# A two-layer attention and expert network on one core: the masked layer's maxima wait for the high parts of a head's operands alone

## The chip, the cores and the metric

The kernel runs on one core of a Trainium2 chip, as one launch. The metric is the device time in microseconds (us) from start to end of that launch; the median of three runs is shown with the lowest and the highest. One more execution is taken with the hardware profiler on; every duration below comes from that execution.

## The reference

The input `x` has 4 batches of 1024 tokens with 128 features. Four blocks follow each other, each added to its input. Three of them hold attention with 16 heads of width 8; in the second attention layer a token sees only itself and earlier tokens (the mask), and every head has 32 further shared features with a rotation by position.

```python
x = x + _L0_attn_ref(_layernorm(x), ...)   # a state-space block
x = x + _L0_ffn_ref(_layernorm(x), ...)    # attention (layer 0), then 8 experts
x = x + _L1_attn_ref(_layernorm(x), ...)   # masked attention with rotation (layer 1)
x = x + _L1_ffn_ref(_layernorm(x), ...)    # attention (layer 2), then 8 experts
# the masked layer:
scores = einsum('bqhd,bkhd->bhqk', q, k) + einsum('bqr,bkr->bqk', q_rope, k_rope)[:, None]
scores = where(causal, -inf, scores / sqrt(40))
w = softmax(scores);  attn = einsum('bhqk,bkhd->bqhd', w, v)
```

The results are compared in float32, so queries and keys are held as sums of three bfloat16 parts each (high, middle, low). High by high, high by middle and middle by high give a good estimate of a score; high by low, low by high and middle by middle bring the rest.

## The kernel before, in words

One program holds all layers. A planner (`order_of_work`) walks through the work once, in Python, and writes out one list of steps; each of the five engines then issues its own instructions in the order of that list, and semaphores tie the engines together. The planner goes by a table of estimated costs; the waits are not among them.

Attention of a layer is done head by head, 64 heads (4 batches of 16), two heads (a pair) at a time. A head passes through these stages:

- **fetch** (the DMA queue of SP, `sync`): the parts of the head's queries and keys, which lie in DRAM, are loaded into one of the layer's slots of the tile `RK`. In the masked layer there are 6 slots, so three pairs fit. The slot of head u is u mod 6, and it is loaded again as soon as the last score tile of the pair that held it before is done on TensorE.
- **maxima** (PE, `maximum`, L978, eight of them a head, one for each 128 queries): the estimate of the scores from the three larger products of parts, whose row maximum DVE takes (L1429). These maxima run some 26 half steps (about 1.6 pairs) ahead of the scores of the same head.
- **cut and send** (POOL L1667 to L1673, PE L1085, ACT, SP L1840): the maxima are cut into bfloat16 parts and loaded as three more rows of the slot.
- **scores** (PE, `main`, L953, L954, and L956 for the mask): one matmul for the three larger products and one for the three smaller ones, added up in a PSUM bank, 28 tiles a pair. ACT takes the exponentials into `PB` (L1252), and PE multiplies these by the values (L1098, `av`).

PE issues maxima of one pair, scores of an earlier one and `av` mixed with each other, and beside them the "side work" of other batches (projections, experts). In the masked layer a slot has four column blocks of 1024 bfloat16 numbers: blocks 0 and 1 hold the parts of queries and keys for the larger products (the "high" half), which maxima and scores read; blocks 2 and 3 hold those for the smaller ones (the "low" half), which only the scores read. A fetch of the masked layer is written for k = 0 (blocks 0 and 1) and then for k = 2 (blocks 2 and 3). Each half is a DMA of the head's own parts (96 KB, `qk_parts`, L1785) and, where the head's place in its batch is below 6, a DMA of the rotated parts that all heads share (384 KB, `rqk_parts`, L1787). For later heads of a batch the shared parts already lie in the slot. So a fetch is 960 KB for heads 0 to 5, 16 to 21, 32 to 37 and 48 to 53, and 192 KB for the others. At a slot's first use a constant `fill` is loaded as well.

All DMAs of a fetch add to one semaphore of the slot, `slot_sem`. The first maximum of a head waits until all of them have landed (L972, `f["total"]`). The scores of that head come later in PE's order, so they need no wait of their own for the fetch.

Of the kernel before, what the change touches and what calls it, by code (L numbers as in the profile page):

```python
# [16 lines left out]
H, HD = 16, 8  # L17
# [164 lines left out]
def order_of_work():  # L182
    P = Order()
# [325 lines left out]
    for h in range(-LEAD, len(halves)):  # L509
        n = sevenths // 7  # L510
# [5 lines left out]
    def fetch():  # L516
        L, u = to_fetch[0]
        ly = LAYERS[L]
        if u % H == 0:
            finish(("qkv", L, u // H))  # L520
        before = user_before(L, u)
        if before is not None:
            lb = LAYERS[before[0]]
            before = main_bank[before[0], lb.n2 * (before[1] // 2 + 1) - 1]
        n = (4 if u % H < ly.slots else 2) if ly.causal else 1
        n += u < ly.slots
        P.do("fetch", L, u, before=before, total=P.count(("slot", ly.slot(u)), 16 * n),
             zero=P.count("zero", 1) if ly.causal and u >= ly.slots else 0)
        to_fetch.pop(0)

# [104 lines left out]
    for h in range(-LEAD, len(halves)):  # L635
# [3 lines left out]
        if h >= 0:  # L639
            L, t = halves[h]  # L640
# [37 lines left out]
M0, E0, M1 = 96, 104, 61  # L678


def build(nc, ins, out):
    P = order_of_work()
    steps, step_of = P.steps, P.step_of
    with ExitStack() as ctx:
# [3 lines left out]
        def sem(name):  # L688
            return ctx.enter_context(nc.semaphore(name))
# [43 lines left out]
        QKD = nc.dram_tensor("qk_parts", (B, 6, 128, 2, 1024), BF16, kind="Internal").ap()  # L733
        RQKD = nc.dram_tensor("rqk_parts", (B, 6, 32, 2, 1024), BF16, kind="Internal").ap()
# [9 lines left out]
                                          "w_l2", "gb", "idx", "rope", "tri", "rk")}  # L744
        parts_sem = [[sem("parts%d_%d" % (b, s)) for s in range(2)] for b in range(B)]
        slot_sem = [sem("slot%d" % s) for s in range(16)]
        sent_sem = [sem("sent%d" % s) for s in range(4)]
        scattered = [sem("scattered%d" % b) for b in range(B)]
        collected = [sem("collected%d" % b) for b in range(B)]
# [54 lines left out]
        def operands(L, u, k, r0, r1):  # L804

            s, r = LAYERS[L].slot(u), 0
            o = 2048 * s + 512 * k
            if not LAYERS[L].causal:
                o, r = 4096 + 1024 * (s // 2), 64 * (s % 2)
            return RK[r + r0:r + r1, o:o + 1024].bitcast(BF16)  # L810
# [114 lines left out]
        def tensor(e):  # L925
            g = Gate(e)
# [14 lines left out]
            def main(L, t, use):  # L941

                ly, (k, n) = LAYERS[L], use
                kt, hh, qh, c0 = ly.mains[t % ly.n2]
                u = 2 * (t // ly.n2) + hh
                ks, diag = slice(128 * kt, 128 * kt + 128), ly.causal and kt in ly.tiles_of[qh]
                if kt == 0:
                    g.wait_ge(sent_sem[u % 4], step_of["send", L, u].more["total"])
                g.wait_ge(bank_free[k], n - 1)
                if ly.causal:  # L950
                    for first, (o, q0, q2) in enumerate(pieces(qh, c0, bank[k], slot(L, u, 0), slot(L, u, 2))):
                        mask = diag and not first
                        e.matmul(o, slot(L, u, 1)[:, ks], q0, start=True, stop=False)  # L953
                        p = e.matmul(o, slot(L, u, 3)[:, ks], q2, start=False, stop=not mask)  # L954
                        if mask:
                            p = e.matmul(bank[k][:, c0:c0 + 128], identb[:, :], maskb[:, 0:128], start=False, stop=True)  # L956
                else:
                    p = e.matmul(bank[k][:, :], slot(L, u, 1, 0, 64)[:, ks], slot(L, u, 0, 0, 64)[:, 512 * qh:512 * qh + 512],  # L958
                                 start=True, stop=True)
                p.then_inc(bank_full[k], 1)  # L960
# [22 lines left out]
            for s in steps:  # L983
                kind, a = s.kind, s.a
                if kind == "turned":
                    site, b, i = a
# [10 lines left out]
                    for j in range(4):  # L997
                        p = e.transpose(bank[k][:, 128 * j:128 * j + 128], src[:, 4 * i + j, :], identf[:, :])
                    p.then_inc(bank_full[k], 1)
                elif kind == "ssm_w":  # L1000
# [3 lines left out]
                    for i, rep in enumerate((a_rep, b_rep)):  # L1004
                        for c in range(2):
                            p = e.matmul(bank[k0][:, 32 * i:32 * i + 32], w_in[:, c, :], rep[:, c, 0:32], start=(c == 0), stop=(c == 1))
                    p.then_inc(bank_full[k0], 1)
                    g.wait_ge(bank_free[k1], n1 - 1)
                    for c in range(2):
                        p = e.matmul(bank[k1][:, 0:128], c_rep[:, c, :], wo_t[:, c, :], start=(c == 0), stop=(c == 1))  # L1010
                    p.then_inc(bank_full[k1], 1)
                    g.wait_ge(bank_free[k2], n2 - 1)
                    for i, rep in enumerate((a_rep, b_rep)):
                        for c in range(2):
                            p = e.matmul(bank[k2][:, i:i + 1], rep[:, c, :], cols[:, 2 + c:3 + c], start=(c == 0), stop=(c == 1))
                    p.then_inc(bank_full[k2], 1)
                elif kind == "ssm":
                    taken(g, step_of["ssm_w",].banks[0:1])
                    for i in range(2):
                        for hf in range(2):  # L1020
                            k, n = s.banks[2 * i + hf]
                            g.wait_ge(bank_free[k], n - 1)
                            for b in range(B):
                                taken(g, step_of["turned", "s2", b, hf].banks)
                                p = e.matmul(bank[k][32 * b:32 * b + 32, :], gsb[:, 32 * i:32 * i + 32],
                                             ZS[:, 1024 * b + 512 * hf:1024 * b + 512 * hf + 512], start=True, stop=True)
                            p.then_inc(bank_full[k], 1)
                elif kind == "ssm_out":
                    b, = a
                    g.wait_ge(ssm_scan, 1)  # L1030
                    taken(g, step_of["ssm_w",].banks[1:2])
                    for i, (k, n) in enumerate(s.banks):
                        g.wait_ge(bank_free[k], n - 1)
                        for j in range(4):
                            t = 4 * i + j
                            p = e.matmul(bank[k][:, 128 * j:128 * j + 128], sv[32 * b:32 * b + 32, 128 * t:128 * t + 128],
                                         h4[32 * b:32 * b + 32, :], start=True, stop=True)
# [6 lines left out]
                elif kind == "qk":  # L1044
                    L, b, c, which = a
# [7 lines left out]
                elif kind == "rope":  # L1053
                    L, b, c, i = a
# [4 lines left out]
                elif kind == "v":  # L1059
                    L, b, c = a  # L1060
                    (k, n), = s.banks
                    g.wait_ge(bank_free[k], n - 1)
                    for j in range(4):
                        p = e.matmul(bank[k][:, 128 * j:128 * j + 128], turned_cols(4 * c + j),
                                     W_QKV[L][2], start=True, stop=True)
# [13 lines left out]
                elif kind == "send":  # L1079
                    L, u = a  # L1080
# [5 lines left out]
                elif kind == "av":  # L1086
                    L, q = a
                    ly = LAYERS[L]
# [6 lines left out]
                    for t in range(4 * q, 4 * q + 4):  # L1095
                        kt, hh, qh, c0 = ly.mains[t % ly.n2]
                        h, j = 2 * (pr % 8) + hh, 2 * hh + qh
                        p = e.matmul(bank[k][32 * j:32 * j + 32, c0:512], VP[:, 8 * (pr // 8) + kt, 9 * h:9 * h + 32],  # L1098
                                     prob(L, t)[:, c0:512], start=(kt == 0), stop=(kt == (ly.tiles_of[qh][-1] if ly.causal else 7)))
                    p.then_inc(av_done if s.more["done"] else bank_full[k], 1)  # L1100
                elif kind == "proj":
                    site, b, c = a
# [5 lines left out]
                    for j in range(4):  # L1108
                        t = 4 * (c % 2) + j
                        p = e.matmul(bank[k][:, 128 * j:128 * j + 128], heads_of(b)[:, 128 * t:128 * t + 128], wo, start=True, stop=True)  # L1110
                    p.then_inc(bank_full[k], 1)
                elif kind == "logits":
                    M, b = a
# [5 lines left out]
                    for j in range(8):  # L1119
                        p = e.matmul(bank[k][:, wd * j:wd * j + wd], turned_cols(8 * b + j), (WT, W2)[M][:, 512:512 + wd],  # L1120
                                     start=True, stop=True)
                    p.then_inc(bank_full[k], 1)
                elif kind == "rank":
                    M, b = a
# [9 lines left out]
                elif kind == "xturn":  # L1134
                    M, b, q = a
# [4 lines left out]
                    for j in range(GROUP):  # L1140
                        p = e.transpose(bank[k][:, 128 * j:128 * j + 128], XSB[:, x["slot"], 128 * j:128 * j + 128], identf[:, :])
                    p.then_inc(bank_full[k], 1)
                elif kind == "up":
                    M, b, j = a
# [5 lines left out]
                    for f in range((2, 4)[M]):  # L1150
                        p = e.matmul(bank[k][:, 128 * f:128 * f + 128], expert(w)[0][:, 128 * f:128 * f + 128],  # L1151
                                     sorted_t(M, b, j), start=True, stop=True)
                    p.then_inc(bank_full[k], 1)
                elif kind == "down":
                    M, b, j = a
# [4 lines left out]
                    for f in range(nf):  # L1160
                        p = e.matmul(bank[k][:, 0:128], HT[:, s.n % HTN, 128 * f:128 * f + 128], expert(w)[1][:, 128 * f:128 * f + 128],  # L1161
                                     start=(f == 0), stop=(f == nf - 1))
# [573 lines left out]
        def sync(e):  # L1736
            g = Gate(e)
            n_out = 0
            for s in steps:
# [12 lines left out]
                elif kind == "xload":  # L1752
                    M, b, q = a
                    k, r = s.more["slot"], 128 * GROUP * q
# [5 lines left out]
                elif kind == "ystore":  # L1760
                    M, b, q = a
                    k, r = step_of["xload", M, b, q].more["slot"], 128 * GROUP * q
# [4 lines left out]
                elif kind == "fetch":  # L1767
                    L, u = a
                    ly = LAYERS[L]
                    t, b, h = ly.slot(u), u // H, u % H  # L1770
                    rows = slice(8 * h, 8 * h + 8)
# [8 lines left out]
                    if ly.causal:  # L1780
                        if u < ly.slots:
                            e.dma_start(RK[M0:E0, 2048 * t:2048 * t + 2048].bitcast(BF16), ins["fill"]).then_inc(slot_sem[t], 16)
                        for k in (0, 2):
                            m = slice(3 * k // 2, 3 * k // 2 + 3)
                            e.dma_start(operands(L, u, k, E0, 128), QKD[b, m, rows].rearrange("m p o c -> m p (o c)")).then_inc(slot_sem[t], 16)  # L1785
                            if h < ly.slots:
                                e.dma_start(operands(L, u, k, 0, 96), RQKD[b, m].rearrange("m p o c -> m p (o c)")).then_inc(slot_sem[t], 16)  # L1787
                    else:
                        if u < ly.slots:
                            e.dma_start(operands(L, u, 0, 48, 64), ins["fill1"]).then_inc(slot_sem[t], 16)  # L1790
                        e.dma_start(operands(L, u, 0, 0, 48), QKD[b, :, rows].rearrange("m p o c -> m p (o c)")).then_inc(slot_sem[t], 16)
                elif kind in ("qk_parts", "rope_parts"):
                    L, b, c, which = a
# [158 lines left out]
```

## Time and profile before

| | us |
|---|---|
| time, median of 3 runs | 2727.24 |
| lowest, highest | 2724.52, 2735.22 |
| profiled execution, its own time | 2731.05 |
| span of the profiled execution, first to last instruction | 2729.3 |
| PE busy | 2339.8 (86%) |
| DVE busy | 1854.0 (68%) |
| ACT busy | 1774.7 (65%) |
| POOL busy | 937.9 (34%) |

The engines of a page are PE (TensorE's matmuls), PEld (its weight loads, which run beside the matmuls), DVE (VectorE), ACT (ScalarE), POOL (GpSimd) and SP (SyncE, here only a DMA queue). An instruction's row names its source line, and behind it what it writes and reads. A number in square brackets is the idle time of the engine just before the instruction, and the name behind the arrow is what ended it. The masked layer's own work on PE (L953) stands between 966 us and 1782 us of the span. PEclk is the granted clock of TensorE as a share: 1.00 is 2.4 GHz, 0.50 is 1.2 GHz.

### The profile page before, as it was taken

How to read it: one execution, taken by the hardware profiler on the slowest of the kernel's cores; microseconds unless marked ns; L12 is line 12 of the kernel's file. 1: busy time of each engine (PE TensorE's matmuls, PEld its weight loads, DVE VectorE, ACT ScalarE, POOL GpSimd, SP SyncE). 2: the span in 40 equal slices, each digit the busy share in tenths (PEclk: the TensorE clock that was granted, in tenths of full speed). 3: DMA queues.
4: the chain of work that ended last, by engine and by line, in shares of the span. 5: the costliest groups of instructions: out<-in, count | busy, mean ns of one | idle time of the engine just before them, and what ended most of it. 6: DMA issues, size and time to landing. Idle time of an engine off the chain costs nothing. (4 is left out here: it accounts for less than half of the span.)

```text
span 2729.3 us, 44206 instructions
## 1 busy us (share of the span) xinstructions
PE 2339.8 (86%) x15879; PEld 910.2 (33%) x15958; DVE 1854.0 (68%) x3041; ACT 1774.7 (65%) x3759; POOL 937.9 (34%) x1573
## 2 busy tenths in 40 slices
PE   5889989888888999888889989988989989989935
PEld 3222223222322344444444444322224323323315
DVE  6779997878787575454555655687986786786410
ACT  4278877767766655545556556578877777777711
POOL 5450142453264266337415124032022223222222
PEclk7699999999999999999999999999999999999967
DMA  4241113122214312431421222112114213312214
GB/s 161 94 126 27 33 32 111 42 65 85 81 27 136 112 52 76 136 93 40 125 78 63 59 63 68 41 37 70 26 29 138 63 31 113 91 31 82 90 38 148
DMA packets 137946, 205.59 MB, mean 75 GB/s; under 512 B 21136, under 2 KB 104464, under 8 KB 137552
## 3 DMA queue, kind: packets, MB, share of 16 engines
q1 hardware_dynamic: 119328, 141.64, 17.7%
q0 software_dynamic: 17536, 59.58, 7.1%
q8 instruction: 128, 2.10, 0.3%
q10 hardware_dynamic: 864, 1.53, 0.2%
q14 instruction: 90, 0.74, 0.1%
HBM read 138.60 MB, written 60.56 MB: 73 GB/s over the span
## 5 line engine op out<-in xcount | busy, mean ns | idle before, releaser
L1252 ACT ACTIVATE PB<-bank 128x512 f32<-128x512 f32 (+3 forms) x2944 | 1439.4, 557 | 578.8 <-PE bank L958 292.9
L1432 DVE TENSOR_REDUCE small<-unit 128x1 f32<-128x1024 f32 x1024 | 1210.2, 1218 | 242.8 <-PE unit L978 233.1
L978 PE MATMUL unit<-RK 61*128 61x512 bf16 (+4 forms) x2764 | 870.5, 375 | 134.3 <-DVE small L1432 74.8
L1098 PE MATMUL bank<-PB,VP 128*32 128x512 f32 (+3 forms) x5888 | 760.8, 570 | 13.5 <-ACT PB L1252 7.9
L958 PE MATMUL bank<-RK 64*128 64x512 bf16 x2048 | 676.5, 386 | 73.3 <-ACT PB L1252 40.1
L1429 DVE CUSTOM_DVE_ANT_0 unit<-unit,maskb 128x640 f32<-128x640 f32 (+7 forms) x512 | 387.6, 770 | 326.8 <-PE unit L978 306.8
L978 PEld LDWEIGHTS unit<-RK 61*128 61x128 bf16 (+1 forms) x2816 | 211.7, 95 | 568.8 <-issue 250.1
L958 PEld LDWEIGHTS bank<-RK 64*128 64x128 bf16 x2048 | 154.4, 94 | 503.5 <-ACT PB L1252 326.6
L1667 POOL CAST small<-small 128x8 bf16<-128x8 f32 x192 | 36.4, 190 | 745.7 <-DVE small L1432 538.5
L954 PE MATMUL bank<-RK 128*128 128x512 bf16 (+2 forms) x959 | 278.4, 299 | 2.4 <-ACT PB L1252 0.9
L953 PE MATMUL bank<-RK 128*128 128x256 bf16 (+3 forms) x934 | 268.5, 298 | 12.7 <-ACT PB L1252 4.5
L1705 POOL DMA_INDIRECT WX<-in_experts,WI x108 | 103.5, 959 | 302.7 <-DVE XSB L1553 153.3
L1098 PEld LDWEIGHTS bank<-PB,VP 128*32 128x32 f32 x5888 | 126.1, 110 | 212.2 <-issue 141.9
L953 PEld LDWEIGHTS bank<-RK 128*128 128x128 bf16 x960 | 94.8, 99 | 72.1 <-issue 30.6
L956 PE MATMUL bank<-maskb,identb 128*128 128x128 bf16 x512 | 113.9, 223 | 0.1
L954 PEld LDWEIGHTS bank<-RK 128*128 128x128 bf16 x960 | 95.6, 100 | 46.0 <-issue 1.1
L1645 POOL TENSOR_TENSOR SC<-SC 128x512 f32<-128x512 f32 (+1 forms) x52 | 60.1, 1156 | 143.6 <-ACT SC L1223 100.4
L1555 DVE COPY XSB<-bank 128x128 f32<-128x128 f32 x60 | 17.3, 289 | 126.1 <-PE bank L1161 125.9
L1625 POOL MEMSET RK<- 3x1024 bf16 x58 | 54.9, 946 | 137.6 <-PE bank L956 134.7
L1161 PE MATMUL bank<-WX,HT 128*128 128x128 f32 x624 | 97.3, 292 | 2.2
L1161 PEld LDWEIGHTS bank<-WX,HT 128*128 128x128 f32 x624 | 78.0, 191 | 55.3 <-ACT HT L1288 19.8
L1713 POOL DMA_INDIRECT W<-y_sorted,IX x64 | 61.3, 957 | 100.3 <-DMA y_sorted<-XSB 82.8
(183 smaller groups left out, 2046.4 us busy)
## 6 DMA issues: line engine op xcount, KB each, us to landing
RK<-qk_parts SPq DMA_DIRECT2D x128, 192.0 KB
qk_parts<-SC SPq DMA_DIRECT2D x48, 384.0 KB, 2.6
RK<-rqk_parts SPq DMA_DIRECT2D x48, 384.0 KB
qk_parts<-SC SPq DMA_DIRECT2D x48, 256.0 KB, 3.1
RK<-qk_parts SPq DMA_DIRECT2D x128, 96.0 KB
XSB<-x_sorted SPq DMA_DIRECT2D x40, 192.0 KB, 4.2
y_sorted<-XSB SPq DMA_DIRECT2D x40, 192.0 KB, 2.2
qk_parts<-SC SPq DMA_DIRECT2D x48, 128.0 KB, 2.9
```

Source lines behind the costliest of these rows:

```text
L953: e.matmul(o, slot(L, u, 1)[:, ks], q0, start=True, stop=False)
L954: p = e.matmul(o, slot(L, u, 3)[:, ks], q2, start=False, stop=not mask)
L956: p = e.matmul(bank[k][:, c0:c0 + 128], identb[:, :], maskb[:, 0:128], start=False, stop=True)
L958: p = e.matmul(bank[k][:, :], slot(L, u, 1, 0, 64)[:, ks], slot(L, u, 0, 0, 64)[:, 512 * qh:512 * qh + 512], start=True, stop=True)
L978: p = e.matmul(unit[k // 2 - 2][:, c0:c1], slot(L, u, 0, 0, rows)[:, 128 * qt:128 * qt + 128], slot(L, u, 1, 0, rows)[:, c0:c1], start=Tru ...
L1098: p = e.matmul(bank[k][32 * j:32 * j + 32, c0:512], VP[:, 8 * (pr // 8) + kt, 9 * h:9 * h + 32], prob(L, t)[:, c0:512], start=(kt == 0), s ...
L1161: p = e.matmul(bank[k][:, 0:128], HT[:, s.n % HTN, 128 * f:128 * f + 128], expert(w)[1][:, 128 * f:128 * f + 128], start=(f == 0), stop=(f ...
L1252: e.activation(prob(L, t)[:, c0:512], bank[k][:, c0:512], ACT.Exp, scale=LAYERS[L].scale).then_inc(bank_free[k], 1)
L1429: e.tensor_tensor_reduce(unit[k // 2 - 2][:, 0:n], unit[k // 2 - 2][:, 0:n], maskb[:, 1152 - n:1152], -1.0, -NEG, ALU.add, ALU.min, m).the ...
L1432: e.tensor_reduce(m, unit[k // 2 - 2][:, :], AX.X, ALU.max, negate=True).then_inc(bank_free[k], 1)
L1705: e.indirect_dma_start(weights(k)[:, 0:(642, 1024)[M]], None, ins["experts%d" % M], bass.IndirectOffsetOnAxis(WI[:, j:j + 1], 0)).then_inc ...
L1713: e.indirect_dma_start(toks(W, b)[:, t, :], None, YSD[b], bass.IndirectOffsetOnAxis(IX[:, t:t + 1], 0)).then_inc(collected[b], 16)
```

## The change

The masked layer gets six more semaphores, `low0` to `low5`, one a slot. The two DMAs (or one) of a fetch's second half, k = 2, now add to the slot's `low` semaphore in place of `slot_sem`. The first maximum of a head waits for `slot_sem` as before, whose total now counts the first half alone (and the `fill`). The first score tile of each head gets a further wait, for `low`. No DMA is added, removed or moved, and neither is any instruction of the engines' work; the layers without a mask are as before.

```diff
-        n = (4 if u % H < ly.slots else 2) if ly.causal else 1
+        n = 2 if ly.causal and u % H < ly.slots else 1
+        low = P.count(("low", ly.slot(u)), 16 * n) if ly.causal else 0
         n += u < ly.slots
-        P.do("fetch", L, u, before=before, total=P.count(("slot", ly.slot(u)), 16 * n),
+        P.do("fetch", L, u, before=before, total=P.count(("slot", ly.slot(u)), 16 * n), low=low,
              zero=P.count("zero", 1) if ly.causal and u >= ly.slots else 0)
...
+        low_sem = [sem("low%d" % s) for s in range(6)]
...
                 if kt == 0:
                     g.wait_ge(sent_sem[u % 4], step_of["send", L, u].more["total"])
+                    if ly.causal:
+                        g.wait_ge(low_sem[ly.slot(u)], step_of["fetch", L, u].more["low"])
...
-                        for k in (0, 2):
+                        for k, there in ((0, slot_sem[t]), (2, low_sem[t])):
                             m = slice(3 * k // 2, 3 * k // 2 + 3)
-                            e.dma_start(operands(L, u, k, E0, 128), QKD[b, m, rows].rearrange("m p o c -> m p (o c)")).then_inc(slot_sem[t], 16)
+                            e.dma_start(operands(L, u, k, E0, 128), QKD[b, m, rows].rearrange("m p o c -> m p (o c)")).then_inc(there, 16)
                             if h < ly.slots:
-                                e.dma_start(operands(L, u, k, 0, 96), RQKD[b, m].rearrange("m p o c -> m p (o c)")).then_inc(slot_sem[t], 16)
+                                e.dma_start(operands(L, u, k, 0, 96), RQKD[b, m].rearrange("m p o c -> m p (o c)")).then_inc(there, 16)
```

On PE the order of the instructions stays; lines below the new ones move by four. These are PE's rows before at the first score tile of head 32, which lies in slot 2; `sent0` tells that its maxima have been sent:

```order
L953 MATMUL bank<-RK 128x128 [waits bank_free0]
L954 MATMUL bank<-RK 128x128
L956 MATMUL bank<-maskb,identb 128x128
L953 MATMUL bank<-RK 128x512 [waits bank_free1,sent0]
L954 MATMUL bank<-RK 128x512
L956 MATMUL bank<-maskb,identb 128x128
L978 MATMUL unit<-RK 128x512 [waits bank_free6]
```

And these are the rows of PE now at the same place, where the fourth names the semaphore of slot 2's low half:

```order
L957 MATMUL bank<-RK 128x128 [waits bank_free0]
L958 MATMUL bank<-RK 128x128
L960 MATMUL bank<-maskb,identb 128x128
L957 MATMUL bank<-RK 128x512 [waits bank_free1,low2,sent0]
L958 MATMUL bank<-RK 128x512
L960 MATMUL bank<-maskb,identb 128x128
L982 MATMUL unit<-RK 128x512 [waits bank_free6]
```

The wait `low2` is all that is new here; 64 such places exist, one a head. The first maximum of head 32 stands 191 rows earlier in the same list (its row is the same before and now, L978 and L982, with the waits `bank_free6,zeroed,slot2`), and the first maximum of head 33 follows it directly, with `slot3`.

## Rows read from the trace of the kernel before

**Rows 1.** The page: busy us (share of the span) xinstructions of each engine.

```profile
PE 2339.8 (86%) x15879; PEld 910.2 (33%) x15958; DVE 1854.0 (68%) x3041; ACT 1774.7 (65%) x3759; POOL 937.9 (34%) x1573
```

**Rows 2.** Waits of PEld, 960 to 1790 us: total us, times, longest us.

```profile
PEld bank L953 <- issue: 30.6, 81, 0.8
PEld bank L1085 <- POOL small L1673: 30.0, 29, 5.0
...
PEld unit L978 <- DMA RK<-rqk_parts: 21.0, 7, 3.5
...
PEld unit L978 <- DMA RK<-qk_parts: 7.1, 2, 4.7
```

**Rows 3.** Timeline of PEld at first maxima of odd heads and head 14: start, us.

```profile
1107.28 0.10 PEld L978 LDWEIGHTS unit<-RK 128*128 128x128 bf16 x1 [4.69 <-DMA RK<-qk_parts]
...
1109.75 0.10 PEld L978 LDWEIGHTS unit<-RK 128*128 128x128 bf16 x1 [2.36 <-DMA RK<-qk_parts]
...
1193.39 0.10 PEld L978 LDWEIGHTS unit<-RK 128*128 128x128 bf16 x1 [1.90 <-DMA RK<-rqk_parts]
...
1362.65 0.11 PEld L978 LDWEIGHTS unit<-RK 128*128 128x128 bf16 x1 [3.06 <-DMA RK<-rqk_parts]
...
1601.55 0.11 PEld L978 LDWEIGHTS unit<-RK 128*128 128x128 bf16 x1 [3.53 <-DMA RK<-rqk_parts]
```

**Rows 4.** Windows, fetch issue to next: length, busy (x) by engine, PEclk, DMA, GB/s.

```profile
1518.33:1538.75 20.42, 19.22 (x157) 9.42 (x158) 12.97 (x33) 12.38 (x32) 3.45 (x10) 1.00 0.08 25
1348.89:1374.17 25.28, 21.96 (x157) 10.26 (x158) 12.97 (x33) 12.59 (x31) 3.45 (x10) 0.86 0.29 82
1374.17:1398.35 24.18, 20.77 (x157) 9.98 (x158) 12.96 (x33) 12.58 (x32) 3.45 (x10) 0.93 0.29 86
1398.35:1422.33 23.98, 20.82 (x157) 9.98 (x158) 13.74 (x34) 12.60 (x32) 3.44 (x10) 0.93 0.39 115
1538.75:1563.01 24.26, 20.82 (x157) 9.80 (x158) 12.97 (x33) 12.38 (x31) 3.44 (x10) 0.93 0.31 86
1563.01:1587.31 24.30, 20.72 (x157) 9.76 (x158) 13.01 (x33) 12.37 (x31) 3.45 (x10) 0.93 0.30 85
1587.31:1613.08 25.77, 21.97 (x157) 10.27 (x158) 13.81 (x34) 12.58 (x31) 3.44 (x10) 0.87 0.37 106
```

**Rows 5.** Timeline of SP: first and last of the eight issues for heads 32, 33.

```profile
1348.89 0.72 SPq L1785 DMA_DIRECT2D RK<-qk_parts  x1
...
1353.35 0.43 SPq L1787 DMA_DIRECT2D RK<-rqk_parts  x1
```

**Rows 6.** Windows around the landing for heads 32, 33, and around 1004 us.

```profile
1352.00:1355.00 3.00, 2.95 (x22) 1.19 (x22) 2.12 (x4) 2.14 (x5) 0.00 (x0) 1.00 0.83 244
1358.00:1360.40 2.40, 1.82 (x14) 0.85 (x10) 1.94 (x5) 1.20 (x3) 0.78 (x4) 1.00 0.19 77
1360.40:1362.60 2.20, 0.00 (x0) 0.00 (x0) 0.24 (x2) 0.05 (x1) 0.78 (x4) 0.83 0.19 73
1362.60:1365.00 2.40, 2.35 (x14) 0.78 (x14) 0.36 (x2) 0.64 (x2) 0.00 (x0) 0.50 0.00 0
1004.05:1011.00 6.95, 6.70 (x67) 3.77 (x69) 5.23 (x27) 3.91 (x13) 6.47 (x7) 1.00 0.01 3
```

**Rows 7.** Timeline of PE at two products of cut maxima.

```profile
1004.05 0.23 PE L1085 MATMUL bank<-identb,small 128*24 128x128 bf16 x1 [1.85 <-POOL small L1673]
...
1198.76 0.28 PE L1085 MATMUL bank<-identb,small 128*24 128x128 bf16 x1 [4.75 <-POOL small L1673]
```

**Rows 8.** Timeline of POOL at two places.

```profile
1195.43 0.96 POOL L1713 DMA_INDIRECT W<-y_sorted,IX  x1 [14.07 <-DMA y_sorted<-XSB]
...
1422.36 1.95 POOL L1625 MEMSET RK<- 3x1024 bf16 x2 [11.34 <-PE bank L956]
```

**Rows 9.** Line L43: the waits that stand as instructions, duration ns min/median/max.

```profile
L43 PEldq EVENT_SEMAPHORE  x817: 51/51/1654, 3.4 to 2704.0; - x164
```

## The prediction, made before the run

> **What bounds the kernel now.** I read the page first: PE is the busiest engine, 2339.8 us of the 2729.3 us span [rows 1]. Whether PE sets the pace where the change acts is a matter of that stage, so next came the waits of the masked layer alone. Three are to be seen there [rows 2]: PE waits for the DMA of the shared rotated parts 7 times, 21.0 us in all and 3.5 us at most; for the DMA of a head's own parts 2 times, 7.1 us; and for POOL's cut maxima 29 times, 30.0 us. The first two end at L978, the maxima, which is where the change acts: 28.1 us of stalls are its whole object.
>
> The timeline says which heads these are [rows 3]. All seven of the first kind stand at the second head of a pair (heads 21, 33, 35, 37, 49, 51, 53), whose 960 KB lie behind the 960 KB of the first head in one queue; the first is the 1.90 us at 1193.39, the last the 3.53 us at 1601.55. The two others are heads 14 and 15, both of one pair.
>
> Last I asked what a stall costs. Cut from one fetch issue to the next, a pair without stall and without side work takes 20.42 us (three more such pairs agree within 0.01 us). Six pairs with the same 157 matmuls and 158 weight loads and one stall each take 25.28, 24.18, 23.98, 24.26, 24.30 and 25.77 us [rows 4], 147.77 together against 6 x 20.42 = 122.52. The excess of 25.25 us holds the six stalls, 21.0 - 1.9 = 19.1 us [rows 2, 3], and 6.1 us more. So nothing hides these stalls: PE is the bound here (19.22 of 20.42 us in a clean pair, DVE 12.97, ACT 12.38). The 6.1 us go with the clock: PEclk is 1.00 in the clean pair and 0.86 to 0.93 in the six [rows 4]; at 1362.60, just after the stall of head 33, it stands at 0.50, that is 1.2 GHz [rows 6].
>
> **What the change takes away.** SP issues the eight DMAs of a pair in 4.9 us, 1348.89 to 1353.78 [rows 5]; they land by 1362.6, and PE reached head 33's first maximum at 1362.65 - 3.06 = 1359.59. The wait now ends when the first half of head 33 has landed. How much earlier is that? From 1358 to 1362.6 the DMA engines are busy by 0.19 of 16, that is three of them, at 77 and 73 GB/s [rows 6]. I read this as the own parts (96 KB a half) running on three engines, and the shared parts (384 KB a half) on all sixteen. The second half then leaves 96 + 384 x 3/16 = 168 KB, 172,000 bytes, on the three: 172,000 / 75,000 = 2.3 us at the middle of the two rates. The nearest other reading, 480 KB at the 244 GB/s of the full queue [rows 6], gives 2.0 us; the slower rate, 73 GB/s, gives 2.36. I take 2.3, since the tail's rows stand at the very place.
>
> - Six stalls of 2.9 to 3.5 us: 6 x 2.3 = 13.8 us go (12.0 to 14.2); 0.6 to 1.2 us of each stay.
> - The clock. After the change the idle gaps are 0.6 to 1.2 us. A gap of 1.85 us at 1004.05 was followed by 1.00 all through the next 6.95 us [rows 6, 7]. So I take back all of the 6.1 us (none at the least).
> - Heads 14 and 15: 15 lands 1109.75 - 1107.28 = 2.47 us after 14 [rows 3], for 192 KB, so half a fetch is 1.2 us. Head 14's maximum starts earlier, but 15's then waits longer; only 15's own half counts: 1.2 us (0 to 2.5). What remains there is still several us, so the clock falls there as before: nothing.
> - Head 21: 1.9 us go at 1193.39 and come back at 1198.76, where PE waits 4.75 us for POOL [rows 7]. POOL's work before it began at 1195.43, released by the landing of an expert's result [rows 8], which no maximum holds up. So nothing (1.9 at most).
>
> **What it adds.** 64 waits on PE, at scores. A low part has landed some 1.6 pairs before its score, so none of them stalls. As an instruction such a wait takes 51 ns [rows 9], 3.3 us for 64 if none lay beside a running matmul. I take nothing, since it runs in PE's sequencer while earlier matmuls run; if that cover failed, 3.3 us come on top. Behind it would wait the score, its exponentials on ACT and `av`. Moved: nothing; SP, POOL, DVE and ACT issue the same instructions in the same order.
>
> The sum: 13.8 + 6.1 + 1.2 = 21.1 us. The profiled execution took 2731.05 us, 1.75 more than its span, so 2709.95 for a like one. It lay 3.8 us above the median of the runs; none of what I remove explains that, so I take the saving off the median: 2727.24 - 21.1 = 2706.
>
> **Two rules weighed.** On the clock, PEclk over the six pairs [rows 4] gives a time at half clock of twice the missing share, 27.3 us in all, while they lost 6.1 us beyond the stalls. The Trainium skill (TensorE: Matmul & The Clock Gate, Terms) puts the penalty at the throttled time by (1 - K/N), which is half of 27.3 here. By that rule the clock returns 13.7 us in place of 6.1, the sum is 28.7 and the time 2698.5. The trace does not agree: the six pairs have 6.1 us to give, because part of the slow time is the stall itself.
>
> On the order of landing, heads 14 and 15 show one queue whose fetches land in the order of issue, 2.47 us apart [rows 3]. The Trainium skill (DMA: Bandwidth & Descriptors, Queues, rings and completion order) says that completion is "not FIFO per issuing engine", and that a later transfer may write before an earlier one. By that rule the first half could land with the second, and nothing would be saved: 2727. The trace speaks for order between heads; for the halves of one head no row decides.
>
> **The rivals.**
>
> 1. The gain is given back at a later wait. PE waits 29 times for POOL's cut maxima [rows 2]; if POOL's work there hung on landings, as at 1198.76, what three stalls of a batch gave would be lost at the end of the batch. Taken for one of the two batches, half of 13.8 + 6.1 goes: 2727.24 - 11.2 = 2716. Against it: POOL sat idle 11.34 us until PE released it at 1422.36 [rows 8], before the cuts that follow; it moves with PE.
> 2. The first half lands no earlier than the whole, as the two halves share one queue and three engines: 2727. For it: no row shows a half landing by itself. Against it: the order of heads 14 and 15.
> 3. The clock returns 13.7 us: 2698.5, as worked out above.
> 4. Slower: each new wait breaks PE's run at a score. PE already has 81 gaps at L953 that nothing explains, 30.6 us, 0.38 us each and 0.8 at most [rows 2]. 64 x 0.38 = 24.3 us makes it 2730; 64 x 0.8 = 51.2 makes it 2757. It turns the gain into a loss from 21.1 / 64 = 0.33 us a wait. Against it: 817 such instructions already stand at 51 ns [rows 9], and a clean pair has 1.2 us of idle PE in all [rows 4].
>
> **How the numbers follow.** 0.5%, about what a measurement of this kernel can tell from no change, is 13.6 us: the border lies at 2713.6. Forecast 0.74, with its own range 2699 to 2714: from 25.25 us and the upper 2.5 of heads 14 and 15 down to the stalls at 2.0 us, the clock half returned and 2 us for the waits; 0.04 of it lies within 0.5%. Rival 1: 0.12, rival 2: 0.05, both within 0.5%. Rival 3: 0.05, faster. Rival 4: 0.04, slower. So faster 0.70 + 0.05 = 0.75, same 0.04 + 0.12 + 0.05 = 0.21, slower 0.04. The range takes in the forecast, rival 1 and the edge of rival 3: 2698 to 2720.
>
> **What the profile after would show.** Right: at L982 the waits for the shared parts fall from 21.0 us to about 5.5, six of 0.6 to 1.2 us and none at head 21; the six pairs take 21 to 21.7 us at a PEclk near 1.00; head 14 still waits some 3 us, and 15 as well; no score waits for a DMA. Wrong: stalls of 3 us that stay (rival 2); longer waits for POOL at the ends of the batches (rival 1); gaps before the first score tile of each head (rival 4); a clean pair that is no longer 20.42 us.

## The result, and the profile after the change

Times are device microseconds.

| | before | after |
|---|---|---|
| median of 12 runs each | 2726.48 (2719.81 to 2735.22) | 2711.94 (2703.66 to 2722.00) |
| profiled execution (its span) | 2731.05 (2729.3) | 2713.51 (2711.7) |
| waits for the shared rotated parts at the maxima, masked layer | 21.0 us, 7 times | 6.5 us, 6 times |
| the six pairs of [rows 4] together | 147.77 us | 131.40 us |

The ratio of the runs is 0.9944, with a 95% interval of 0.9929 to 0.9959: the change takes 11 to 19 us, 14.5 by the medians and 17.5 between the two profiled executions. Forecast were 21.1 us and 2706.0, with a range of 2698 to 2720. The direction is right and the time lies within the range; the saving was put some 4 to 7 us too high. Which term was too high is the subject of what follows.

First the page: busy time, share of the span and number of instructions of each engine, which answers to [rows 1].

```profile
PE 2329.3 (86%) x15879; PEld 908.0 (33%) x15958; DVE 1857.6 (69%) x3041; ACT 1775.1 (65%) x3759; POOL 937.7 (35%) x1573
```

The instruction counts are the same to the last one (waits are not counted in them). PE is busy for 10.5 us less with the same matmuls: that is clock, not work. The rest of the 17.6 us by which the span shrank was idle time.

Next the waits of PEld in the masked layer (total us, times, longest us), which answer to [rows 2]; four has been added to each line number by the new code above it.

```profile
PEld bank L1089 <- POOL small L1677: 32.2, 32, 5.8
PEld bank L957 <- issue: 30.0, 77, 0.8
PEld unit L982 <- DVE small L1433: 28.2, 36, 3.3
...
PEld unit L982 <- DMA RK<-rqk_parts: 6.5, 6, 1.4
PEld unit L982 <- DMA RK<-qk_parts: 6.3, 2, 3.2
```

The reader is to see four things. The wait the change aims at has shrunk from 21.0 to 6.5 us. The idle time that nothing explains at the score tiles (L957, before L953) is the same, 30.0 for 30.6 us: the new wait breaks nothing. The waits of heads 14 and 15 fell little, from 7.1 to 6.3 us. And a line that the prediction did not look at has grown: the maxima wait 28.2 us for DVE. The row of before that answers to it was

```profile
PEld unit L978 <- DVE small L1429: 21.8, 34, 3.2
```

so 6.4 us and two occasions have come on top, at most 3.3 us long. Where they are is told by the same windows as in [rows 4] (length; busy us and instructions of PE, PEld, DVE, ACT, POOL; PEclk; DMA share; GB/s). First a clean pair, then the three pairs of the first of the batches, from head 32 on, then those from head 48 on:

```profile
1510.75:1531.16 20.41, 19.21 (x157) 9.41 (x158) 12.97 (x33) 12.37 (x32) 3.45 (x10) 1.00 0.08 25
1349.02:1369.46 20.44, 19.24 (x157) 9.40 (x158) 12.98 (x33) 12.38 (x32) 3.45 (x10) 1.00 0.33 102
1369.46:1390.32 20.86, 19.23 (x157) 9.41 (x158) 12.98 (x33) 12.38 (x32) 3.45 (x10) 1.00 0.35 100
1390.32:1414.74 24.42, 20.69 (x157) 10.06 (x158) 13.71 (x34) 12.64 (x32) 3.45 (x10) 0.93 0.40 112
1531.16:1551.59 20.43, 19.23 (x157) 9.42 (x158) 12.99 (x33) 12.39 (x32) 3.45 (x10) 1.00 0.35 102
1551.59:1572.00 20.41, 19.21 (x157) 9.42 (x158) 13.01 (x33) 12.37 (x31) 3.45 (x10) 1.00 0.34 102
1572.00:1596.84 24.84, 20.60 (x157) 10.07 (x158) 13.72 (x34) 12.71 (x32) 3.44 (x10) 0.93 0.41 110
```

Four pairs have become clean ones, within 0.44 us. The third pair of each batch has not: 23.98 became 24.42 us and 25.77 became 24.84. These two have a mark that could be read before the change was made: DVE has 34 instructions there and 33 in the others, here and in [rows 4].

The timeline of PEld shows what PE waits for in these pairs (start, duration, operation, in brackets the idle time before it and what ended it):

```profile
1107.65 0.10 PEld L982 LDWEIGHTS unit<-RK 128*128 128x128 bf16 x1 [3.11 <-DMA RK<-qk_parts]
1110.97 0.10 PEld L982 LDWEIGHTS unit<-RK 128*128 128x128 bf16 x1 [3.23 <-DMA RK<-qk_parts]
1360.67 0.10 PEld L982 LDWEIGHTS unit<-RK 128*128 128x128 bf16 x1 [0.94 <-DMA RK<-rqk_parts]
1408.18 0.10 PEld L982 LDWEIGHTS unit<-RK 128*128 128x128 bf16 x1 [3.04 <-DVE small L1433]
1584.08 0.10 PEld L982 LDWEIGHTS unit<-RK 128*128 128x128 bf16 x1 [1.37 <-DMA RK<-rqk_parts]
```

At 1360.67 the wait of head 33 is 0.94 us, in place of 3.06 [rows 3]. At 1408.18, in the third pair, PE waits 3.04 us for DVE; at 1590.55, in the other third pair, it does so for 3.30 us. DVE's own timeline says why it is late:

```profile
1406.79 0.95 DVE L1439 RECIPROCAL DC<-DC 128x128 f32<-128x128 f32 x1 [4.08 <-DMA DC<-sums]
1407.66 0.41 DVE L1433 CUSTOM_DVE_ANT_0 unit<-unit,maskb 128x256 f32<-128x256 f32 x1
```

This is the one instruction that this pair has over the others, the step `rate`: the reciprocal of the sums of a batch's sixteen heads, which come back by a DMA. DVE works in order. It stands idle for 4.08 us until the sums land, and the maximum in the next row, whose bank PE wants back, stands behind it. In the kernel before, the same instruction waited as well, but for 2.19 us, and just behind PE's stall, which had ended at 1411.96. The second row is PE's weight load there for the maximum that now stands at 1408.18; it has no wait for DVE:

```profile
1414.88 0.95 DVE L1435 RECIPROCAL DC<-DC 128x128 f32<-128x128 f32 x1 [2.19 <-DMA DC<-sums]
...
1417.33 0.10 PEld L978 LDWEIGHTS unit<-RK 128*128 128x128 bf16 x1 [0.62 <-issue]
```

Counted from the pair's fetch issue, the reciprocal starts at 16.53 us before (1414.88 - 1398.35) and at 16.47 us now (1406.79 - 1390.32): the sums land no later than they did. But DVE comes to it at 12.39 us in place of 14.34, since PE's stall no longer holds up the maxima in front of it. And PE comes to the maximum of these rows at 14.82 us (1408.18 - 3.04 - 1390.32), where the stall and the slow clock behind it had brought it there only at 18.36 (1417.33 - 0.62 - 1398.35), when DVE's wait was over.

### The profile page after: what moved, and what is told of

It reads as the page before. It is cut to its first block and busy times, and to the rows that moved or that the text cites. A ratio compares the mean times of both kernels' runs of the same rounds, so it can differ in the third digit from the quotient of the medians.

```text
span 2711.7 us, 44229 instructions
## 1 busy us (share of the span) xinstructions
PE 2329.3 (86%) x15879; PEld 908.0 (33%) x15958; DVE 1857.6 (69%) x3041; ACT 1775.1 (65%) x3759; POOL 937.7 (35%) x1573
## 5 line engine op out<-in xcount | busy, mean ns | idle before, releaser
L982 PE MATMUL unit<-RK 61*128 61x512 bf16 (+4 forms) x2764 | 868.0, 373 | 124.6 <-DVE small L1436 74.6
L1102 PE MATMUL bank<-PB,VP 128*32 128x512 f32 (+3 forms) x5888 | 754.9, 566 | 13.6 <-ACT PB L1256 8.0
L982 PEld LDWEIGHTS unit<-RK 61*128 61x128 bf16 (+1 forms) x2816 | 211.2, 95 | 553.6 <-issue 242.3
L957 PE MATMUL bank<-RK 128*128 128x256 bf16 (+3 forms) x934 | 266.2, 296 | 12.4 <-ACT PB L1256 4.5
L957 PEld LDWEIGHTS bank<-RK 128*128 128x128 bf16 x960 | 94.3, 98 | 71.1 <-issue 30.0
```

The lines of the kernel that those rows point to most:

```text
L982: p = e.matmul(unit[k // 2 - 2][:, c0:c1], slot(L, u, 0, 0, rows)[:, 128 * qt:128 * qt + 128], slot(L, u, 1, 0, rows)[:, c0:c1], start=Tru ...
```

## The experiments

Five kernels were run. Pairs below are named by their first head.

**Both waits.** The changed kernel, in which the maxima wait for the low half again; the new waits at the scores stay. What is left of the change is its semaphores and its 64 waits.

```diff
                     g.wait_ge(slot_sem[ly.slot(u)], f["total"])
+                    if ly.causal:
+                        g.wait_ge(low_sem[ly.slot(u)], f["low"])
                     g.wait_ge(zeroed, f["zero"])
```

> The changed kernel, with the semaphores split as there and the new waits at the scores kept, but the first maximum of a head waits for the low half as well. Theory (the whole gain is the shorter wait of the maxima, and the 64 new waits cost nothing): back to the time of the kernel before, 2726 us, ratio 0.999 to 1.001; the six pairs take 24 to 26 us again, their stalls 2.9 to 3.5 us. Rival (the new waits cost 51 ns each and hide a part of the gain): 2730 us, ratio 1.0012. Rival (the gain came from something else than the wait): stays near 2712 us.

Measured: 2725.42 (2722.10 to 2743.05), ratio to before 1.0002 (0.9986 to 1.0017). So the 64 waits at the scores, and as many more here at the maxima, cost nothing that can be measured (0.17% of 2725, 4.6 us, at the end of the interval), and the whole gain of the change comes from the maxima starting earlier. The windows of three pairs (32, 34 and 48; columns as above), and the two stalls in the first two of them (the profile finds no releaser for the wait, which stands here as an instruction of its own):

```profile
1346.62:1369.20 22.58, 19.42 (x159) 9.40 (x158) 12.97 (x33) 12.37 (x32) 3.45 (x10) 1.00 0.32 92
1369.20:1394.88 25.68, 22.04 (x159) 10.27 (x158) 12.98 (x33) 12.60 (x32) 3.45 (x10) 0.87 0.28 82
1535.56:1559.31 23.75, 21.02 (x159) 9.93 (x158) 12.96 (x33) 12.55 (x32) 3.45 (x10) 0.93 0.30 87
```

```profile
1360.40 0.10 PEld L984 LDWEIGHTS unit<-RK 128*128 128x128 bf16 x1 [3.08 <-issue]
1383.47 0.11 PEld L984 LDWEIGHTS unit<-RK 128*128 128x128 bf16 x1 [3.56 <-issue]
```

(The two profiles above lack some matmul records: these pairs have 157 matmuls there and 159 here.) These rows say something that was not asked. Pair 32 has a stall of 3.08 us and the full clock throughout: it loses 22.58 - 20.42 = 2.16 us, not 3.08. Pair 34 has 3.56 us and a clock of 0.87: it loses 5.26. So a stall alone costs about 0.9 us less than it is long, and the clock, where it falls, costs more than the prediction had it. Both come back below.

**Late reciprocal.** The changed kernel, in which the masked layer's `rate` is moved in DVE's order behind the four maxima that follow it. Only DVE's program differs.

```diff
-            for s in steps:
+            def rates_late(k):
+                out, held = [], []
+                for s in steps:
+                    if s.kind == "rate" and s.a[0] == 1:
+                        held.append([s, k])
+                        continue
+                    out.append(s)
+                    if s.kind == "score":
+                        for x in held:
+                            x[1] -= len(s.more["units"])
+                    while held and held[0][1] <= 0:
+                        out.append(held.pop(0)[0])
+                return out + [x[0] for x in held]
+
+            for s in rates_late(4):
```

> The changed kernel, with one instruction of the masked layer's batches moved on DVE alone: the reciprocal of the sums (L1439), which waits for a DMA, stands four maxima later. Theory (the third pair of a batch gave its gain back because DVE waits in order for the landing of the sums, with the maxima queued behind it): the pairs from heads 36 and 52 fall from 24.43 and 24.84 us to about 21, the wait of 2.4 to 2.6 us at L982 for DVE goes; 2704 us, ratio 0.9917. Rival (the rates come later and the projections pay for it, or the third pairs are bound by something else): 2712 us, ratio 0.9944, third pairs still over 24 us.

Measured: 2703.10 (2700.00 to 2711.54), ratio to before 0.9916 (0.9896 to 0.9937). The windows of the two third pairs, and the reciprocal:

```profile
1386.96:1407.54 20.58, 19.44 (x159) 9.42 (x158) 13.56 (x34) 12.38 (x32) 3.45 (x10) 1.00 0.35 107
1563.79:1584.34 20.55, 19.45 (x159) 9.41 (x158) 13.57 (x34) 12.39 (x32) 3.45 (x10) 1.00 0.38 107
```

```profile
1404.28 0.95 DVE L1453 RECIPROCAL DC<-DC 128x128 f32<-128x128 f32 x1
```

It no longer waits for its DMA (no idle time stands in brackets), the third pairs are clean, and their 24.42 + 24.84 - 20.58 - 20.55 = 8.1 us account for the 7.6 to 8.8 us (by the ratios and by the medians) that this kernel lies below the change. The two intervals against before overlap a little (0.9929 is the lower end of the one, 0.9937 the upper end of the other), so the times alone would not quite settle it; the windows do. DVE's wait for the sums is the cause of what was lost in these two pairs.

**Late reciprocal without the change.** The same edit to the kernel before. It asks whether the reciprocal was a cost all along, or became one when PE's stall went.

```diff
+            def rates_late(k):
...
-            for s in steps:
+            for s in rates_late(4):
```

> The kernel before, with the same reciprocal four maxima later on DVE. Theory (before, the stall of PE lay over DVE's wait, so that wait cost nothing): no change, 2726 us, ratio 0.999 to 1.001; third pairs 24 to 25.8 us as before. Rival (DVE's wait costs by itself, with or without the stall): 5 us less, 2721 us, ratio 0.998.

Measured: 2728.47 (2723.87 to 2733.22), ratio 1.0009 (0.9998 to 1.0021): no gain at all. The windows of pairs 36, 48 and 52:

```profile
1398.18:1422.42 24.24, 20.85 (x160) 9.76 (x159) 13.68 (x34) 12.49 (x33) 3.53 (x11) 0.93 0.31 92
1538.91:1560.86 21.95, 19.44 (x159) 9.42 (x158) 12.97 (x33) 12.37 (x32) 3.45 (x10) 1.00 0.33 95
1585.11:1609.56 24.45, 21.02 (x159) 9.80 (x158) 13.57 (x34) 12.39 (x32) 3.45 (x10) 0.93 0.32 90
```

The third pairs take 24 us either way. PE, held up by its own operands and by the slow clock behind that stall, comes to the maxima in question only after the sums have landed, and DVE's wait costs nothing. It shows only when PE's stall has gone.

**High halves first.** The changed kernel with another order on SP's queue: the high halves of both heads of a pair are issued first, then both low halves. The maxima of the second head should then find their operands earlier still.

```diff
-                        for k, there in ((0, slot_sem[t]), (2, low_sem[t])):
-                            m = slice(3 * k // 2, 3 * k // 2 + 3)
...
+                        halves_now = ((u, 0),) if u % 2 == 0 else ((u, 0), (u - 1, 2), (u, 2))
+                        for v, k in halves_now:
+                            there = (low_sem if k else slot_sem)[ly.slot(v)]
+                            m, mine = slice(3 * k // 2, 3 * k // 2 + 3), slice(8 * (v % H), 8 * (v % H) + 8)
...
```

> The changed kernel, with the issue order of a pair's fetches changed on SP: the high halves of both heads first, then both low halves. The second head's high half then lands about 2.3 us earlier and its six stalls of 0.9 to 1.4 us end. Theory (these rests cost nothing but 0.45 us each in two pairs, since a pair without stall has PE wait 0.91 us for DVE at the same place): 2711 us, within 2 us of the changed kernel, ratio 0.994; the pair from head 34 goes from 20.86 to 20.42 us, the others stay. Rival (the rests cost their length, 6.5 us in all, as the prediction had it): 2706 us, ratio 0.992.

Measured: 2711.49 (2709.87 to 2717.97), ratio 0.9948 (0.9929 to 0.9967): the change's own time. Pairs 14, 34 and 36:

```profile
1102.28:1122.75 20.47, 16.11 (x125) 8.40 (x124) 8.09 (x24) 9.30 (x27) 5.66 (x13) 0.92 0.31 95
1367.95:1388.37 20.42, 19.43 (x159) 9.41 (x158) 12.97 (x33) 12.38 (x32) 3.45 (x10) 1.00 0.35 103
1388.37:1412.82 24.45, 21.05 (x159) 10.11 (x158) 13.70 (x34) 12.58 (x31) 3.45 (x10) 0.93 0.39 112
```

Pair 14 gains 2.07 us (22.54 in the change) and pair 34 0.44; the third pair keeps its 24.4. So the third pair's loss does not hang on when its operands land. The 2.5 us that the first two give are below what the time can tell.

**Both edits.** High halves first and the late reciprocal together, as the version with everything that the windows had shown to help. Its two edits are those above.

> The changed kernel with both edits: the high halves of a pair issued first on SP, and the reciprocal four maxima later on DVE. Theory: the two add up, since they act on different pairs: 2.1 us at the pair from head 14 (22.54 to 20.47 us) beside the 8 us of the later reciprocal, all six pairs at 20.4 to 20.6 us; 2701 us, ratio 0.991. Rival (the rests of the stalls had kept DVE's wait covered, and without them it is back): third pairs over 22 us, 2706 us, ratio 0.993.

Measured: 2704.15 (2699.02 to 2705.60), ratio 0.9914 (0.9900 to 0.9927), the lowest ratio of all, but not to be told from the late reciprocal alone by the time. All six pairs are clean; the two third ones are

```profile
1388.99:1409.41 20.42, 19.43 (x159) 9.43 (x158) 13.56 (x34) 12.38 (x32) 3.45 (x10) 1.00 0.37 108
1566.62:1587.04 20.42, 19.43 (x159) 9.43 (x158) 13.56 (x34) 12.37 (x32) 3.45 (x10) 1.00 0.37 108
```

The six pairs and pair 14 over all kernels, in us from one fetch issue to the next (that of the pair after):

| pair | before | after | both waits | late reciprocal | late, without the change | high first | both edits |
|---|---|---|---|---|---|---|---|
| 14 | 22.55 | 22.54 | 22.91 | 22.35 | 22.88 | 20.47 | 20.27 |
| 32 | 25.28 | 20.44 | 22.58 | 20.64 | 23.93 | 20.43 | 20.42 |
| 34 | 24.18 | 20.86 | 25.68 | 20.42 | 23.98 | 20.42 | 20.43 |
| 36 | 23.98 | 24.42 | 24.26 | 20.58 | 24.24 | 24.45 | 20.42 |
| 48 | 24.26 | 20.43 | 23.75 | 20.45 | 21.95 | 20.42 | 20.42 |
| 50 | 24.30 | 20.41 | 24.17 | 20.53 | 24.25 | 20.42 | 20.42 |
| 52 | 25.77 | 24.84 | 24.54 | 20.55 | 24.45 | 24.97 | 20.42 |

## Why the prediction was right in kind and too high in size

**The first half lands earlier: right.** The forecast was 2.3 us off each stall, with 0.6 to 1.2 us left. The stalls that remain are 0.91 to 1.37 us; head 33's fell from 3.06 to 0.94. The trace also holds the updates of both semaphores: of head 33 the first half has landed 11.61 us after the pair's fetch issue and the second 13.85, and 2.2 us lie between the two at all six places. Rival 2, halves that land together, is out. The Trainium skill (DMA: Bandwidth & Descriptors, Queues, rings and completion order), which says that completion is not first in, first out, did not bear on these halves: they landed in the order of issue at all six places.

**"0.6 to 1.2 us of each stay": near in the trace, wrong in the sum.** Two of the six, 1.36 and 1.37 us, lie above it. The prediction let what stays of a stall cost its length. A clean pair has PE idle at the same place already:

```profile
1529.94 0.10 PEld L978 LDWEIGHTS unit<-RK 128*128 128x128 bf16 x1 [0.91 <-issue]
```

(kernel before, timeline of PEld). The remainder lies under that gap and costs nothing, so four pairs came back to 20.41 to 20.86 us where 21 to 21.7 had been written. They gave back 15.9 of their 16.3 us of excess; by the prediction's terms it would have been four sixths of 13.8 + 6.1, 13.3 us.

**The clock: the mechanism right, the term too small.** For the same reason the stalls explain less of the 25.25 us of excess than the 19.1 us they measure: 19.1 - 6 x 0.91 = 13.6 us, which leaves 11.6 for the clock, not 6.1. PE's busy time in [rows 4] says the same without any stall: 127.06 us in the six pairs against 6 x 19.22 = 115.32, so 11.7 us more for the same matmuls. The first two rows of the experiment with both waits show the same apart: 2.16 us lost with a stall of 3.08 and PEclk 1.00, 5.26 us with one of 3.56 and 0.87. Here the Trainium skill (TensorE: Matmul & The Clock Gate, Terms) had the better figure: its penalty, worked out in the prediction, was 13.7 us. The sentence there that "the trace does not agree" was a fault of the subtraction, not of the trace. The clock stayed at 1.00 in the four pairs, as forecast.

**Rival 1, in kind: this is the step that failed.** Under "what it adds" the prediction said that nothing moves on DVE, and took the six stalls and their clock as gone in all six pairs; of a later wait it considered POOL's cuts alone, at 0.12. The sum holds a third of 13.8 + 6.1, 6.6 us, for the third pairs of the batches. They gave 0.5 us (-0.44 and +0.93). What took the stall's place was DVE's reciprocal, which waits in order for the sums, and with the wait of 3 us the clock fell again, to 0.93. The late reciprocal shows it (both pairs clean, 8.1 us), and the same edit to the kernel before shows that DVE's wait had cost nothing while PE stalled. The prediction asked of POOL whether it moves with PE; of DVE it should have asked the same. DVE's maxima did, by 1.95 and 2.21 us in the two third pairs; the sums landed only 0.06 and 0.44 us earlier. The sign for it stood in [rows 4]: 34 instructions for 33 in the two third pairs.

**Heads 14 and 15: 1.2 forecast, 0.0 came.** Head 15's first maximum came 0.75 us earlier after the pair's fetch issue than before. But the half clock lasts as long in this pair as it did (PEclk is 0.85 over the pair in both kernels), and more of it now lies behind that maximum, on PE's work in place of its wait. The rows from the maximum on, before first:

```profile
1109.75:1112.59 2.84, 2.84 (x15) 0.80 (x15) 0.36 (x2) 0.64 (x2) 0.00 (x0) 0.50 0.02 6
1112.59:1121.96 9.37, 9.30 (x88) 6.20 (x88) 4.17 (x14) 6.05 (x19) 0.98 (x1) 1.00 0.08 15
```

```profile
1110.97:1114.00 3.03, 3.02 (x16) 0.92 (x16) 0.36 (x2) 0.64 (x2) 0.00 (x0) 0.50 0.08 27
1114.00:1123.92 9.92, 9.85 (x86) 6.47 (x86) 4.18 (x14) 6.12 (x19) 0.98 (x1) 0.92 0.08 19
```

Before, the clock is whole again in the second row; now that row has 0.92, which is some 1.6 us more at half clock (2 x 0.08 x 9.92). PE is at work nearly throughout in both, and takes 12.87 us for what took 12.14: the loss of 0.73 us is clock and no wait, and what was won before went into it.

**Head 21: nothing, as forecast.** Its stall is gone and POOL's wait behind it has grown from 4.75 [rows 7] to 5.52 us:

```profile
1200.51 0.28 PE L1089 MATMUL bank<-identb,small 128*24 128x128 bf16 x1 [5.52 <-POOL small L1677]
```

The pair is 1.26 us shorter all the same, since PE spent 6.83 us at half clock there for 10.24 before. That need not be the change's doing: with both waits, where head 21 waits 2.03 us for its operands as before, the pair is as short (windows of the kernel before, of the change, and with both waits):

```profile
1179.38:1209.77 30.39, 23.36 (x168) 11.69 (x171) 14.04 (x36) 13.20 (x34) 11.15 (x18) 0.83 0.41 113
1181.35:1210.48 29.13, 22.30 (x168) 11.48 (x171) 14.05 (x36) 13.14 (x34) 11.15 (x18) 0.88 0.43 118
1179.05:1208.29 29.24, 22.36 (x171) 11.30 (x171) 14.03 (x36) 13.00 (x34) 11.16 (x18) 0.88 0.43 116
```

DVE's reciprocal waits in this third pair of a batch as well, 3.92 us before and 3.90 now. The late reciprocal leaves the pair at 29.13 us: here PE waits for POOL at the same time.

**The added waits: nothing, as forecast.** The ratio of 1.0002 with both waits says so; rival 4 is out, and so is 24 us. Only 23 of the 64 became an instruction of their own: line L43 has 840 of these on PE now, 817 before [rows 9].

**The account.** 21.1 us were forecast. The four pairs gave 15.9 in place of 13.3 (+2.6), the third pairs 0.5 in place of 6.6 (-6.1), heads 14 and 15 nothing in place of 1.2 (-1.2): 16.4 us. The profiles differ by 17.5; the other 1.1 us is 1.5 us lost ahead of the masked layer, 2.6 gained behind it, and differences of 0.6 to 1.4 us of both signs at its other pairs (head 21's among them) that nearly cancel; no edit explains them. Two errors of opposite sign, one in the reading of the stalls and one in what comes late next, left the forecast 4 to 7 us off. That they partly cancelled is luck.

**Open.** What makes the sums come back so late was not tried. In the changed kernel SP issues the DMA that sends them out at 1398.24 and the one that fetches them at 1404.94. In the masked layer's last batch, where no fetch of such a pair stands ahead in the queue, these are the last two rows:

```profile
1398.24 1.13 SPq L1824 DMA_DIRECT2D sums<-OS  x2
...
1404.94 0.35 SPq L1831 DMA_DIRECT2D DC<-sums  x1
...
1773.53 1.14 SPq L1824 DMA_DIRECT2D sums<-OS  x2
...
1776.05 0.39 SPq L1831 DMA_DIRECT2D DC<-sums  x1
```

From the end of the first issue to the second 5.6 us pass in the one place and 1.4 us in the other. By the semaphore updates of the trace the last of the 1.9 MB of the pair's fetch lands at 1404.15, and the sums, sent out behind it, at 1404.88. So the rows speak for the fetch holding the sums up; no run moved it.

## What to carry to other kernels

When a wait is taken off the bounding engine, go through every engine that feeds it in that stretch and ask what it waits for itself, and whether that will come earlier too: an in-order instruction that waits for a DMA there can cost nothing until the stall goes, and then it stands in front of everything behind it. A place in a repeating pattern that has one instruction more than its neighbours is where to look first. And what a stall costs is its length less the idle time that the same place has in a clean repetition; what remains of the excess is the clock's.

## What the runs showed of the hardware

The length of a stall alone did not decide whether the clock fell after it. In pair 32 of the kernel with both waits a stall of 3.08 us left PEclk at 1.00, and in pair 48 of the kernel before with the late reciprocal one of 2.46 us did (21.95 us, shown above); a stall of 2.90 us in pair 36 of the kernel before, and one of 2.66 us in pair 48 with both waits, went with 0.93. The last three stalls, in this order:

```profile
1552.07 0.10 PEld L978 LDWEIGHTS unit<-RK 128*128 128x128 bf16 x1 [2.46 <-DMA RK<-rqk_parts]
...
1411.96 0.10 PEld L978 LDWEIGHTS unit<-RK 128*128 128x128 bf16 x1 [2.90 <-DMA RK<-rqk_parts]
...
1548.92 0.10 PEld L984 LDWEIGHTS unit<-RK 128*128 128x128 bf16 x1 [2.66 <-issue]
```

So the stall of 2.66 us cost 23.75 - 22.58 = 1.2 us more than the one of 3.08. A forecast for such a place has to be a range: over the 20.42 us of a clean pair the stalls in the six pairs of these three kernels cost 1.5 to 2.2 us where the clock stayed, and 3.3 to 5.4 us where it fell.
